# Gate row added to tiles 4 to 15 of the mask by accumulating transfers

### Which function is being tuned?

```python
h = jnp.maximum(_layernorm(x, axis=-1), 0.0)
s_src = jnp.einsum('bnh,h->bn', h, attn_w_src)
s_dst = jnp.einsum('bnh,h->bn', h, attn_w_dst)
scores = s_src[:, :, None] + s_dst[:, None, :] + attn_b[0]
scores = jax.nn.leaky_relu(scores, negative_slope=0.2)
adj = adjacency_matrix.astype(jnp.float32) + jnp.eye(N, dtype=jnp.float32)[None]
scores = jnp.where(adj == 0, -jnp.inf, scores)
attn = jax.nn.softmax(scores, axis=-1)
out = x + jnp.einsum('bij,bjh->bih', attn, h)
```

### Which lines change?

In tiles 4 to 15 of each block the gate row is added to the mask in place, by three transfers for each block that accumulate into the mask, and the scores of these tiles read the mask itself. Tiles 0 to 3 keep the addition on VectorE. GpSimd issues the transfers of a block when its gate row is there, and only then the loads of the adjacency of the block two further on. The loads of block 3 wait for scores instead of closings, and ScalarE's second use of a gate row's buffer waits for the transfers that read it.

```diff
--- before.py
+++ after.py
@@ -189,6 +189,7 @@
         gate_spread = sem("gate_spread")
         gate_row_ready = sem("gate_row_ready")
         gated_ready = sem("gated_ready")
+        gate_added = [[sem(f"gate_added{b}_{g}") for g in range(G)] for b in range(Q)]
         score_ready = sem("score_ready")
         prob_ready = sem("prob_ready")
         prob_hi_ready = sem("prob_hi_ready")
@@ -300,12 +301,18 @@
         def _(pool):
             def load_adj(b, g):
                 if b >= SLOTS:
-                    pool.wait_ge(gated_ready, T * (b - SLOTS) + GROUP * (g + 1))
+                    pool.wait_ge(score_ready, T * (b - SLOTS) + GROUP * (g + 1))
                 load = P * GROUP * C
                 first = N * P * FIRST[b] + g * load
                 pool.dma_start(masks(b)[:, GROUP * g:GROUP * (g + 1), :],
                                adj_t[first:first + load].rearrange("(p t i) -> p t i", p=P, t=GROUP)) \
                     .then_inc(adj_loaded[b][g], 16)
+
+            def add_gate(b, g):
+                pool.wait_ge(gate_row_ready, b + 1)
+                pool.dma_start(masks(b)[:, GROUP * g:GROUP * (g + 1), :],
+                               gate_row[:, b % 2, :, :].broadcast_to([P, GROUP, C]), accum_op=ALU.add) \
+                    .then_inc(gate_added[b][g], 16)
 
             def norm_scalars(k):
 
@@ -337,9 +344,12 @@
                 norm_scalars(k)
                 if 3 <= k < 3 + G:
                     load_adj(0, k - 3)
-            for b in range(1, Q):
-                for g in range(G):
-                    load_adj(b, g)
+            for b in range(Q):
+                if b + 1 < Q:
+                    for g in range(G):
+                        load_adj(b + 1, g)
+                for g in range(1, G):
+                    add_gate(b, g)
 
 
         @block.scalar
@@ -392,7 +402,9 @@
             def take_gate_row(b):
                 act.wait_ge(gate_spread, b + 1)
                 if b >= 2:
-                    act.wait_ge(gated_ready, T * (b - 1))
+                    act.wait_ge(gated_ready, GROUP * (b - 1))
+                    for g in range(1, G):
+                        act.wait_ge(gate_added[b - 2][g], 16)
                 row = turn_ps[:, :, :].rearrange("p w i -> p (w i)")
                 nc.scalar.activation(gate_row[:, b % 2, 0, :], row, ACT.Copy).then_inc(gate_row_ready, 1)
 
@@ -609,11 +621,16 @@
                     dve.wait_ge(d_steep_ready, 1)
                 if j == 0:
                     dve.wait_ge(s_row_ready, b + 1)
-                dve.wait_ge(gated_ready, u + 1 if u < 2 else 2 * (q + 1))
+                if j < GROUP:
+                    dve.wait_ge(gated_ready, u + 1 if u < 2 else GROUP * b + (j | 1) + 1)
+                    closed = gated[:, q % 2, half, :]
+                else:
+                    dve.wait_ge(gate_added[b][j // GROUP], 16)
+                    closed = masks(b)[:, j, :]
                 if q >= 2:
                     dve.wait_ge(prob_ready, u - 3)
                 nc.vector.scalar_tensor_tensor(score[:, q % 2, half, :], s_row[:, b % 2, :], d_steep[:, j:j + 1],
-                                               gated[:, q % 2, half, :], ALU.max, ALU.add).then_inc(score_ready, 1)
+                                               closed, ALU.max, ALU.add).then_inc(score_ready, 1)
 
             def low_half(u):
 
@@ -709,7 +726,8 @@
                 if k == K - AHEAD:
                     low_halves(q + 1)
                 if q + AHEAD < PAIRS:
-                    close_pair(q + AHEAD)
+                    if (q + AHEAD) % K < GROUP // 2:
+                        close_pair(q + AHEAD)
                     score_unit(2 * (q + AHEAD))
                     score_unit(2 * (q + AHEAD) + 1)
                 if q + 1 < PAIRS and k != K - AHEAD:
```

### What does the profiler show before the change?

One profiled execution on the slowest core, in us unless ns is written; L12 is line 12 of the kernel. 1 busy time (PEld: TensorE's weight loads), 2 busy tenths in 40 slices (PEclk: granted clock), 3 DMA queues, 4 the chain that ended last, 5 costly groups with the idle time before them and its releaser, 6 DMA issues.

```text
span 227.5 us, 4525 instructions; the slowest of 8 cores (226.9 to 227.5 us)
## 1 busy us (share of the span) xinstructions
PE 206.6 (91%) x1717; PEld 120.1 (53%) x1717; DVE 185.0 (81%) x327; ACT 142.6 (63%) x206; POOL 21.5 (9%) x57
## 2 busy tenths in 40 slices
PE   0669988796998999999998999999999999999993
PEld 0469953353554555555554555555555555555551
DVE  0797899899999996999999789999987699762005
ACT  3398788479998665684995594867746375542000
POOL 2468840000000000000000000000000000000000
PEclk9999999997999999999999999999999999999999
DMA  5898999999964131112000002100000012000004
GB/s 121 269 325 134 148 163 154 130 175 170 174 122 76 21 57 38 40 55 94 3 1 0 3 0 95 73 19 3 1 3 1 23 72 92 3 0 3 0 0 184
DMA packets 7097, 17.33 MB, mean 76 GB/s; under 512 B 803, under 2 KB 803, under 8 KB 7076
## 3 DMA queue, kind: packets, MB, share of 16 engines
q0 software_dynamic: 2304, 8.39, 23.2%
q1 hardware_dynamic: 4624, 8.65, 12.0%
q10 hardware_dynamic: 148, 0.01, 0.0%
HBM read 21.24 MB, written 4.19 MB: 112 GB/s over the span
## 4 chain that ended last, share of the span: by engine, by line
PE 49%; DVE 27%; issue 9%; ACT 2%; DVEq 1%; ACTq 0%
PE acc L799 14%; PE acc L798 14%; PE acc L797 14%; DVE prob_lo L629 4%; DVE best L548 4%; DVE score L615 3%; DVE h_lo L514 3%; DVE gated L602 3%; DVE dot_junk L508 3%; DVE mask L526 2%; PE acc_rest L810 2%; PE acc_rest L814 2%; PE acc_rest L812 2%; DVE x_sb L653 1%; DVE open_d L535 1%
## 5 line engine op out<-in xcount | busy, mean ns | idle before, releaser
L797 PE MATMUL acc<-h_hi,prob_hi 128*128 128x460 f16 x256 | 92.0, 359 | 0.9 <-DVE prob_lo L622 0.9
L799 PE MATMUL acc<-h_hi,prob_lo 128*128 128x460 f16 x256 | 92.1, 360 | 0.0
L798 PE MATMUL acc<-h_lo,prob_hi 128*128 128x460 f16 x256 | 92.1, 360 | 0.0
L408 ACT ACTIVATE prob<-score,dots 128x512 f32<-128x512 f32 x64 | 43.8, 718 | 37.1 <-DVE score L615 36.7
L615 DVE SCALAR_TENSOR_TENSOR score<-s_row,d_steep,gated 128x512 f32<-128x512 f32 x64 | 45.3, 748 | 1.5 <-DVE gated L595 0.2
L629 DVE SCALAR_TENSOR_TENSOR prob_lo<-prob,prob_hi 128x1024 f16<-128x1024 f32 x31 | 37.8, 1219 | 7.2 <-ACT prob_hi L423 7.2
L423 ACT ACTIVATE prob_hi<-prob 128x1024 f16<-128x1024 f32 x31 | 32.8, 1057 | 11.3 <-PE acc L799 8.8
L799 PEld LDWEIGHTS acc<-h_hi,prob_lo 128*128 128x128 f16 x256 | 25.0, 97 | 25.4 <-issue 0.7
L797 PEld LDWEIGHTS acc<-h_hi,prob_hi 128*128 128x128 f16 x256 | 24.9, 97 | 20.5 <-DVE prob_lo L622 1.4
L798 PEld LDWEIGHTS acc<-h_lo,prob_hi 128*128 128x128 f16 x256 | 24.9, 97 | 19.0 <-issue 0.7
L370 ACT ACTIVATE open_d<-mask,dots 128x512 f16<-128x512 f16 x48 | 31.0, 708 | 0.1
(11 more groups left out here) (70 smaller groups left out, 174.7 us busy)
## 6 DMA issues: line engine op xcount, KB each, us to landing
mask<-in_adj POOLq DMA_DIRECT2D x16, 512.0 KB, 12.6
x_sb<-in_x SPq DMA_DIRECT2D x8, 512.0 KB, 10.2
out<-x_sb SPq DMA_DIRECT2D x16, 256.0 KB, 2.1
w_src_b<-in_w_src SPq DMA_DIRECT2D x1, 256.0 KB, 11.4
score<-in_w_dst ACTq DMA_DIRECT2D x1, 2.0 KB
score<-in_b ACTq DMA_DIRECT2D x1, 0.0 KB
w_sb<-in_w ACTq DMA_DIRECT2D x1, 4.0 KB, 7.1
```

The lines of the kernel that those rows point to most:

```text
L408: nc.scalar.activation(prob[:, q % 2, half, :], score[:, q % 2, half, :], ACT.Exp, bias=dots[:, j, 0:1]).then_inc(prob_ready, 1)
L797: nc.tensor.matmul(out_main, p_hi, hi[:, 0:MAIN], start=start, stop=False)
L798: nc.tensor.matmul(out_main, p_hi, lo[:, 0:MAIN], start=False, stop=False)
L799: last = nc.tensor.matmul(out_main, p_lo, hi[:, 0:MAIN], start=False, stop=stop)
```

### What were the times without the change?

| | before |
|---|---|
| median of 3 runs | 230.07 us (229.86 to 230.39) |
| profiled execution, its own time | 229.36 us |
| its span, slowest core | 227.5 us |
| granted clock of the cores in that execution | 0.992 to 1.0 |
| TensorE matmuls busy | 206.6 us, 91% of the span |
| VectorE busy | 185.0 us, 81% |
| ScalarE busy | 142.6 us, 63% |
| adjacency loads | 16, issued by GpSimd |

### Did it help?

Run time went down by 1.1%.

| | before | changed |
|---|---|---|
| median, first measurement | 230.07 us (229.86 to 230.39, 5 runs) | 227.65 us (227.11 to 228.53, 5 runs) |
| ratio, 95% interval | | 0.9888 (0.9859 to 0.9917) |
| median, measured again on another chip | 230.35 us (23 runs) | 229.26 us (12 runs) |
| ratio, 95% interval | | 0.9941 (0.9908 to 0.9973) |
| spans of the 8 cores, profiled execution | 226.9 to 227.5 us | 222.6 to 226.7 us |

The kernel became faster by 2.4 us, and by 1.1 us in the second measurement. The spread of the cores changed more than the time: before, they ended within 0.6 us of each other, and now within 4.1 us. The time is that of the slowest core.

The account below looks back on a forecast made before the run. The prediction took TensorE to bound the kernel from about 45 us on, except where VectorE feeds it late; 230.07 - 3.5 + 2.4 gave about 229.0 us, with a range of 226.7 to 232.8 us.

Parts of the forecast that it names:

- The gain lies in the waits, not in the 17 us taken off VectorE: 24 closings, about 17 us, leave VectorE; most lies under a busy TensorE and gives nothing, only TensorE's waiting can come back.
- About 3.5 us come back: TensorE's waits from about 45 us on: those for low halves and one for a later block's search return about 3.5 us.
- 0.7, nearly 2.0 and 1.0 us: Parts returned: 0.7 us of the longest low-half wait, nearly all 2.0 us of the others, 1.0 us of the search wait.
- The first transfer lands at 50 to 53 us and VectorE waits 0.5 to 4 us, likely 2.4: Block 0's first transfer, wanted at 49.5 us, lands later; VectorE's standstill, likely 2.4 us, falls in full on TensorE's path.
- The price of 3 to 6 us for a transfer: Block 0's first transfer reads two operands where a load reads one: estimated 3 to 6 us, against about 3 us.
- the queue ahead of it decides: Transfers saturated until 60 us; the eighth load, last ahead of block 0's first transfer, lands at about 47 us.
- The sum: Whole kernel: 230.07 us before, less 3.5 us of waits, plus 2.4 us of VectorE's standstill, gives about 229.0 us.
- later transfers and loads come in time: After block 0's first transfer, the later transfers and the later adjacency loads come in time.

### Why was the prediction right or wrong?

**The main cause.** TensorE sets the time from 45 us on, except where VectorE feeds it late. Before the change it waited 4.1 us in four waits for low halves in the first block and 1.0 us for the search of the third; after it, only the first of the four was left. (The 0.9 us before the very first unit stands in both.) On a core whose first transfer lands in time, the stretch from the third unit to the end fell from 174.5 to 171.0 us and the span from 227.2 to 222.6 us. On a core where it lands late, TensorE's first wait is 2.2 to 3.4 us (up to 4.3 us in the second measurement) instead of 1.4 us, and its clock may fall to half behind it. It lands late where the adjacency loads ahead of it were slow: the last of them landed at 46.3 us on a core in time and at 48.3 us on the slowest one, and the transfer 2.7 and 2.8 us later. The slowest core counts, so of 4 us on the best cores the time kept 2.4 us in one measurement and 1.1 us in the other.

**The gain lies in the waits, not in the 17 us taken off VectorE: right.** VectorE's busy time fell by 16.1 us. With the transfers in the last three blocks alone, 18 of the 24 closings were off VectorE and the spans fell by only 1.1 us on average, with the four waits of the first block back at 4.1 us. With the transfers in the first block alone one low-half wait remained and the 1.0 us search wait was back, and a core whose transfer landed in time took 172.2 us from its third unit to its end, 2.3 us less than before the change. The 2.3 and the 1.1 us make up nearly all of the 3.5 us of the whole change.

**About 3.5 us come back: too low.** It was put together from 0.7, nearly 2.0 and 1.0 us. The undelayed core shows 0.7 us in the first wait and 3.5 us behind it, 4.2 us. The listed waits (2.0 and 1.0 us) understate the loss: with the first transfer left out and two closings put back on VectorE, a single later wait listed with 0.54 us went with 0.7 to 1.2 us more from the third unit to the end.

**The first transfer lands at 50 to 53 us and VectorE waits 0.5 to 4 us, likely 2.4: right on half of the cores, wrong on the other half.** The forecast had one landing for all. In each measurement four of the eight cores landed before 50 us, and nothing waited there. The other four landed at 50.1 to 51.1 us in the first measurement, with VectorE waiting 0.7 to 1.9 us, and at 50.3 to 52.7 us in the second, with 1.2 to 2.9 us. The price of 3 to 6 us for a transfer was too high: on the late cores of the first measurement it took 2.7 to 2.8 us from the landing of the load ahead of it, and from 130 to 138 us on core 1, with nothing else in the queue, three transfers moved at 156 to 173 GB/s, so about 3 us each, like a load. That the queue ahead of it decides was right: with block 2's four loads put ahead of it VectorE waited 8.8 to 14.6 us and the kernel took 241.1 us.

**The step that is missing: the clock.** The forecast counted VectorE's standstill once on TensorE's path. On core 1 TensorE waited 3.2 us and was then granted half its clock (0.50 from 54 to 57 us, 0.56 from 57 to 60 us), which cost 2.1 us more; on core 6 it cost 1.1 us. Core 5 waited 3.4 us in the same execution, kept 1.00 and paid nothing beyond its wait: 170.9 us from the third unit to the end, against 173.1 and 172.1. With 1.7 us of extra matmuls put into the wait, every core of the profiled execution had a mean clock of 0.997 or more, and core 6 took 171.0 us instead of 172.1. In the median the extra matmuls showed no gain (a ratio of 0.9905 to the kernel before, against 0.9888 and 0.9941 for the change): a late landing costs the slowest core with or without the fall. The Trainium skill, TensorE: Matmul & The Clock Gate, Part 1, says that the gate has two states and that an idle TensorE drops to the lower one. The trace agrees in the levels: the stretches show 1.00 and 0.50, which are 2.4 and 1.2 GHz, and the fall came behind the wait. It also shows that idling alone did not decide here, as the clock fell behind waits of 2.1 us before the change and stayed up behind one of 3.4 us after it. Before the change the clock fell too, on two of eight cores behind a 2.1 us wait, and cost nothing: such a core took the same 174.5 us from the third unit to the end, with 2.8 us of low-half waits listed instead of 4.1: the later waits absorbed it. With those waits gone, a fall shows in full.

**The sum.** 230.07 - 3.5 + 2.4 was to be 229.0 us. In the first measurement it was 227.65 us. The range held both measurements. In the second one it was 229.26 us, close to the 229.0, and that is luck in part, as errors of the terms cancel: the gain was 0.7 us too small, and the clock was left out. For the core that set the time of the profiled execution the terms are: -4.2 us of waits, +1.8 us for the late landing (3.2 us instead of 1.4 us) and +2.1 us for the clock, which is -0.3 us. It ended 0.8 us before the slowest core of the kernel before; 0.3 us of the rest is that its first unit began at 45.02 instead of 45.31 us, and 0.2 us is unexplained. In the second measurement the slowest core lost 2.6 us by the late landing (4.0 us instead of 1.4) and about 1.8 us by the clock.

**That later transfers and loads come in time: right.** In both profiles of the changed kernel VectorE waited for no transfer or load from 44 us on but the first.

### What carries over to other kernels?

Work moved from a busy engine to the DMA queue gives back only the waits of the bottleneck that this engine had caused; read those, and look where they lie, before pricing the work moved. The first transfer of such a series inherits the queue ahead of it, and its landing differs between cores that share a memory: judge it on the slower core of each pair, since that one sets the time. When waits of TensorE are taken away, one that stays and grows can cost again in clock, here up to 2.1 us behind a 3.2 us wait, which the waits behind it used to hide.

### What did the runs show of the hardware?

- Within each pair of neighbouring cores one loaded clearly faster than the other from 24 to 42 us (166 and 141, 174 and 153, 175 and 150, 171 and 145 GB/s), and which one it was changed from execution to execution (in the second measurement core 5 was faster than core 4, and core 6 faster than core 7).
- A transfer that accumulates f16 from SBUF into SBUF, 512 KB in rows of 1 KB, moved about as fast as a plain load. Its issue took GpSimd longer: 1.85 us on average, against 0.58 us (median) for a load in the kernel before. The loads issued right behind such transfers took as long, 2.2 to 2.5 us each, so the longer issue is not the transfer's alone.
- TensorE's clock fell to half behind waits of 2.1, 2.7 and 3.2 us and stayed at full behind others of 2.1 and 3.4 us. A fall cost nothing where later waits followed, and 0.5 to 2.1 us where none did.

The page of the changed kernel shows the cost of the issues, in the fifth part (line, engine, operation, count, then busy us and mean ns of one). The issues of a block overlap, so the 12 keep GpSimd busy for 15.7 us and not for 12 times 1.85 us:

```profile
L313 POOL DMA_DIRECT2D mask<-gate_row x12 | 15.7, 1852 | 125.9 <-ACT gate_row L409 125.9
```

For the first transfer the issue is part of the 6.3 to 9.4 us from issue to landing; of the later ones nothing waited.
